# A decoder layer: the cross stage in another order of steps

**Profiler page.** How to read it: one execution, slowest core, us unless ns; L and a number is a source line. 1 busy time by engine, 2 the same in 40 slices (tenths; PEclk the granted TensorE clock), 3 DMA queues, 4 the chain that set the end, 5 groups by cost and what they waited for, 6 DMA issues and landing times.

```text
span 593.1 us, 10105 instructions
## 1 busy us (share of the span) xinstructions
PE 540.4 (91%) x3458; PEld 442.5 (75%) x3459; DVE 262.8 (44%) x579; ACT 181.7 (31%) x339; POOL 114.2 (19%) x174
## 2 busy tenths in 40 slices
PE   7999999999999999999978989588999999999940
PEld 7989899898998989889866766465666767676620
DVE  6363643626345364543458886451222222222246
ACT  4453343433334343343315434012221222122200
POOL 1030210211111120210142365620000000000064
PEclk9999999999999999999999999789999999999985
DMA  9920010201002020078998575410313322100033
GB/s 248 314 91 2 24 65 0 88 0 65 23 0 88 0 87 2 0 168 289 346 349 294 196 267 197 133 64 19 124 45 123 124 70 89 35 24 31 29 106 124
DMA packets 47319, 64.37 MB, mean 109 GB/s; under 512 B 9280, under 2 KB 39616, under 8 KB 46272
## 3 DMA queue, kind: packets, MB, share of 16 engines
q1 hardware_dynamic: 39712, 54.48, 28.9%
q10 hardware_dynamic: 6048, 5.38, 2.9%
q0 software_dynamic: 1536, 4.20, 2.2%
HBM read 36.72 MB, written 22.54 MB: 100 GB/s over the span
## 4 chain that ended last, share of the span: by engine, by line
PE 73%; DVE 10%; issue 9%; POOL 4%; DMA 2%; ACT 1%; DVEq 0%; POOLq 0%; ACTq 0%
PE ps_qkgv L1312 16%; PE ps_qkgv L1079 16%; PE ps_y L1331 9%; PE ps_qkgv L1091 8%; PE ps_y L1128 7%; PE ps_o L1113 4%; PE ps_s L1102 3%; DVE wo_s L789 2%; PE ps_s L1344 2%; PE ps_y L1285 1%; POOL y_got L651 1%; PE ps_y L1190 1%; PE ps_y L1241 1%; POOL x_sorted L628 1%; DVE pT L739 1%
## 5 line engine op out<-in xcount | busy, mean ns | idle before, releaser
L1312 PE MATMUL ps_qkgv<-w,xtT 128*128 x320 | 98.2, 460 | 1.2 <-issue 0.7
L592 POOL TENSOR_TENSOR sq_acc<-sq_acc,o_sq 128x512 f32<-128x512 f32 x32 | 47.2, 1474 | 222.9 <-ACT o_sq L434 216.4
L1312 PEld LDWEIGHTS ps_qkgv<-w,xtT 128*128 128x128 f32 x320 | 59.4, 191 | 31.2 <-issue 1.7
L1079 PE MATMUL ps_qkgv<-xh,w_l 128*128 128x512 f32 x192 | 65.2, 421 | 0.0
L1079 PE MATMUL ps_qkgv<-xh,w_h 128*128 128x512 f32 x192 | 59.5, 391 | 1.4 <-ACT w_h L396 1.4
L1331 PE MATMUL ps_y<-w,hidT 128*128 x240 | 59.1, 388 | 1.1 <-ACT hidT L544 1.1
L1079 PE MATMUL ps_qkgv<-xl,w_h 128*128 128x512 f32 x192 | 60.0, 394 | 0.0
L1017 DVE TENSOR_TENSOR hid<-act_h,ps_qkgv 128x352 f32<-128x352 f32 x40 | 20.9, 521 | 87.9 <-ACT act_h L529 87.9
L739 DVE TENSOR_TENSOR pT<-ps_s,decay 128x512 f32<-128x512 f32 x32 | 22.1, 691 | 67.0 <-PE ps_s L1102 67.0
L1331 PEld LDWEIGHTS ps_y<-w,hidT 128*128 128x128 f32 x240 | 42.5, 190 | 12.3 <-issue 8.0
L1079 PEld LDWEIGHTS ps_qkgv<-xh,w_h 128*128 128x128 f32 x192 | 36.0, 188 | 9.8 <-ACT w_h L396 1.6
(11 more groups left out here) (202 smaller groups left out, 914.1 us busy)
## 6 DMA issues: line engine op xcount, KB each, us to landing
w<-in_w SPq DMA_DIRECT2D x8, 1408.0 KB, 5.9
x_sorted<-zero SPq DMA_DIRECT2D x1, 8192.0 KB, 26.2
y_sorted<-zero SPq DMA_DIRECT2D x1, 8192.0 KB, 51.0
w_raw<-in_wa SPq DMA_DIRECT2D x16, 384.0 KB, 3.6
w<-in_w2a SPq DMA_DIRECT2D x8, 640.0 KB, 3.8
xt_rows<-x_sorted ACTq DMA_DIRECT2D x21, 128.0 KB, 2.0
y_sorted<-y_rows ACTq DMA_DIRECT2D x20, 128.0 KB, 1.8
wv_raw<-in_wv SPq DMA_DIRECT2D x8, 256.0 KB, 2.9
```

Source lines behind the costliest of these rows:

```text
L592: nc.gpsimd.tensor_tensor(half, half, o_sq[s % 2][:, :], ALU.add).then_inc(s_sqa, 1)
L1079: ins = mm(bank[:, :], w[:, k, which, :], x[:, k, toks], start=(i == 0), stop=(i == len(passes) - 1))
L1312: ins = mm(sc_all[:, 2 * c + g, 0:HB], xtT[par][:, k, :], w13[:, bass.ds(at, 1), k, col:col + HB].rearrange("p a n -> p (a n)"), start=(k ...
```

**Starting point.**

| What | Value |
|---|---|
| Median of 3 runs | 596.41 us (595.41 to 600.54) |
| Profiled execution, its time and its span | 594.93 us, 593.1 us |
| TensorE, VectorE, ScalarE, GpSimd busy over the span | 540.4, 262.8, 181.7, 114.2 us |
| From 300 to 320 us: TensorE, VectorE busy, granted clock | 15.43, 13.28 us, 0.91 |
| From 340 to 360 us | 17.51, 16.96 us, 1.00 |
| From 360 to 380 us | 14.87, 10.23 us, 0.98 |
| From 380 to 400 us | 15.32, 9.38 us, 0.77 |

**Task.**

```python
x = _layernorm(x + _L0_attn_ref(x, ...))               # linear attention, 16 heads of 128
x = _layernorm(x + _L0_xattn_ref(x, ctx_512, ctx_512, Wc, bc))
x = _layernorm(x + _L0_ffn_ref(x, Wg, w1, w3, w2))     # 8 experts, 2 for each token

def _L0_xattn_ref(q, k, v, Wc, bc):
    ...
    scores = jnp.einsum('bghsd,bgtd->bghst', qh, kh) * scale
    probs = jax.nn.softmax(scores, axis=-1)
    out = jnp.einsum('bghst,bgtd->bghsd', probs, vh)
    ...
    return out @ Wc.T + bc

def _L0_ffn_ref(hidden_states, Wg, w1, w3, w2):
    ...
    probs = jax.nn.softmax(x @ Wg.T, axis=-1)
    topk_vals, topk_idx = jax.lax.top_k(probs, TOP_K)
    topk_vals = topk_vals / jnp.sum(topk_vals, axis=-1, keepdims=True)
    ...
    for e in range(NUM_EXPERTS):
        h = jax.nn.silu(x @ w1[e].T) * (x @ w3[e].T)
        out = out + combine[:, e:e + 1] * (h @ w2[e].T)
```

**Patch.** The steps of the cross stage are put in another order, with one step more at the end. TensorE begins a step with the value product, whose probabilities it now turns one step earlier; the routing of a tile comes one step later. Both normalisations of the stage go from VectorE to ScalarE, as scale and offset, with the offset made on GpSimd. A row's slot is summed by VectorE in one instruction for each of its two experts, where GpSimd had a product and three halving sums. The largest logits are read from PSUM, without a copy, and the counts take the two choices as they are, without their sum. The three extra products in each step with a value product are gone, and so are the three in each of the two steps ahead of those; now three stand in each of the four steps ahead of the first value product, and eight ahead of the last tile's turn. The rest of the diff renames semaphores and adapts buffers and waits.

```diff
-        CROSS_STEPS = range(-4, TT + 2)
+        CROSS_STEPS = range(-4, TT + 3)
...
+                if has(p + 1):
+                    prob_copy(p + 1, 0)
+                if has(p):
+                    act.wait_ge(s_xot, p + 1)
+                    if p >= 1:
+                        act.wait_ge(s_wcd, p)
+                    nc.scalar.activation(xoT[:, :, :].rearrange("p k t -> p (k t)"),
+                                         ps_x[:, 0:HID], ACT.Copy).then_inc(s_xoT, 1)
+                if has(p + 1):
+                    prob_copy(p + 1, 1)
+                if has(p + 3):
+                    q = p + 3
+                    act.wait_ge(s_r1, q + 1)
+                    nc.scalar.activation(x_rows[:, q, :], acc[:, q, :], ACT.Identity, bias=off1[:, q:q + 1],
+                                         scale=rs1[:, q:q + 1]).then_inc(s_x1, 1)
+                if has(p - 1):
+                    q = p - 1
+                    act.wait_ge(s_r2, q + 1)
+                    nc.scalar.activation(x2[:, q, :], z2[q % 2][:, :], ACT.Identity, bias=off2[:, q:q + 1],
+                                         scale=rs2[:, q:q + 1]).then_inc(s_x2, 1)
+                if has(p + 2):
+                    for f in range(2):
+                        exponentials(p + 2, f)
...
-                nc.gpsimd.tensor_tensor(pos_of[:, q, :, :], pick[:, q, :, :],
-                                        pos[:, q, None, :].to_broadcast([P, 2, E]), ALU.mult
-                                        ).then_inc(s_po2, 1)
-                for n, half in enumerate((4, 2, 1)):
-                    pool.wait_ge(s_po2, 4 * q + n + 1)
-                    nc.gpsimd.tensor_tensor(pos_of[:, q, :, 0:half], pos_of[:, q, :, 0:half],
-                                            pos_of[:, q, :, half:2 * half], ALU.add).then_inc(s_po2, 1)
-                pool.wait_ge(s_po2, 4 * q + 4)
-                nc.gpsimd.tensor_copy(slot_of[:, q, :], pos_of[:, q, :, 0]).then_inc(s_slots, 1)
+                pool.wait_ge(s_pos, 2 * q + 2)
+                nc.gpsimd.tensor_copy(slot_of[:, q, :], slot_f[:, q, :]).then_inc(s_slots, 1)
...
+            def root_and_offset(q, mv, rs, off, eps_and_root, done):
+
+                inv_root(rs[:, q:q + 1], mv[:, q, 1:2], eps_and_root, eps_and_root, 2 * q + 1, eps_ln[:, :])
+                pool.wait_ge(eps_and_root, 2 * q + 2)
+                nc.gpsimd.tensor_scalar(off[:, q:q + 1], mv[:, q, 0:1], rs[:, q:q + 1], -1.0, ALU.mult, ALU.mult
+                                        ).then_inc(done, 1)
+
             for p in CROSS_STEPS:
...
-                if p == TT - 1:
-                    scatter(p - 2)
+                if has(p - 3) and p < TT:
+                    scatter(p - 3)
                 if has(p + 4):
-                    q = p + 4
-                    pool.wait_ge(s_m1, q + 1)
-                    inv_root(rs1[:, q:q + 1], mv1[:, q, 1:2], s_e1, s_r1, q + 1, eps_ln[:, :])
+                    pool.wait_ge(s_m1, p + 5)
+                    root_and_offset(p + 4, mv1, rs1, off1, s_e1, s_r1)
                 if has(p):
                     pool.wait_ge(s_m2, p + 1)
-                    inv_root(rs2[:, p:p + 1], mv2[:, p, 1:2], s_e2, s_r2, p + 1, eps_ln[:, :])
-                if has(p - 2) and p != TT - 1:
-                    scatter(p - 2)
+                    root_and_offset(p, mv2, rs2, off2, s_e2, s_r2)
+                if has(p - 3) and p >= TT:
+                    scatter(p - 3)
...
-                if has(p + 3):
-
-                    q = p + 3
-                    dve.wait_ge(s_r1, q + 1)
-                    nc.vector.tensor_scalar(x_rows[:, q, :], acc[:, q, :], mv1[:, q, 0:1], rs1[:, q:q + 1],
-                                            ALU.subtract, ALU.mult).then_inc(s_x1, 1)
...
-                if has(p - 1):
-                    q = p - 1
-                    dve.wait_ge(s_r2, q + 1)
-                    nc.vector.tensor_scalar(x2[:, q, :], z2[q % 2][:, :], mv2[:, q, 0:1], rs2[:, q:q + 1],
-                                            ALU.subtract, ALU.mult).then_inc(s_x2, 1)
                 if has(p):
 
...
+                if has(p - 3):
+
+                    q = p - 3
                     dve.wait_ge(s_cnt, q + 1)
-                    tt(pos[:, q, :], ps_x1[:, E:2 * E], base[:, :], ALU.add).then_inc(s_pos, 1)
+                    for k in range(2):
+                        nc.vector.tensor_tensor_reduce(out=pos_of[:, q, k, :], in0=ps_x1[:, E:2 * E],
+                                                       in1=pick[:, q, k, :], scale=1.0, scalar=0.0, op0=ALU.mult,
+                                                       op1=ALU.add, accum_out=slot_f[:, q, k:k + 1]).then_inc(s_pos, 1)
                 if has(p + 2):
                     q = p + 2
+                    dve.wait_ge(s_sc, q + 1)
+                    if q >= 1:
+                        dve.wait_ge(s_sub, 2 * q)
+                    tred(pmax[:, :].rearrange("p (r c) -> p r c", r=NR),
+                         sc_all[:, :, 0:2 * P].rearrange("p r (c t) -> p r c t", t=SEQ), AX_X, ALU.max
+                         ).then_inc(s_mx, 1)
...
+                    dve.wait_ge(s_rt, q + 1)
+                    nc.vector.max(best[:, q, :], ps_x1[:, 0:E]).then_inc(s_sort, 1)
+                    dve.wait_ge(s_sort, q + 1)
+                    nc.vector.max_index(best_at[:, q, :], best[:, q, :], ps_x1[:, 0:E]).then_inc(s_at, 1)
+                    dve.wait_ge(s_at, q + 1)
+                    tt(pick[:, q, :, :], numbers[:, None, 0:E].to_broadcast([P, 2, E]),
+                       best_at[:, q, 0:2, None].to_broadcast([P, 2, E]), ALU.is_equal).then_inc(s_pk2, 1)
+                    dve.wait_ge(s_pk2, q + 1)
+                    tt(sofar[:, q + 1, :, :], sofar[:, q, :, :], pick[:, q, :, :], ALU.add).then_inc(s_both, 1)
...
-                    nc.vector.tensor_copy(logit[:, q, :], ps_x1[:, 0:E]).then_inc(s_lg, 1)
...
-                    nc.vector.tensor_copy(chosen[:, q, :], best_at[:, q, 0:2]).then_inc(s_ch, 1)
...
-                    tt(both[:, q, :], pick[:, q, 0, :], pick[:, q, 1, :], ALU.add).then_inc(s_both, 1)
-                    dve.wait_ge(s_both, 2 * q + 1)
-                    tt(sofar[:, q + 1, :], sofar[:, q, :], both[:, q, :], ALU.add).then_inc(s_both, 1)
...
+                if p < 0:
+                    if p == CROSS_STEPS[0]:
+                        pe.wait_ge(s_ya[1], 2 * PAIRS)
+                    keep_busy(3, ps_x[:, 0:HID], ones[:, :], wc[:, 0, :])
...
+                        pe.wait_ge(s_pT[b], p + 1)
+                    for j in range(XH // 2):
+                        f, r = j // NR, j % NR
+                        for b in range(2):
+                            ins = mm(ps_x[b * SEQ:(b + 1) * SEQ, j * VW:(j + 1) * VW],
+                                     probT[f][:, r, b * SEQ:(b + 1) * SEQ],
+                                     v_all[:, 2 * p + b, 2 * f + r // 2, :], start=True, stop=True)
+                    ins.then_inc(s_pvx, 1)
...
+                if has(p - 3):
+
+                    q = p - 3
+                    pe.wait_ge(s_both, q + 1)
+                    pe.wait_ge(s_at, min(q + 1, TT))
+                    if q == TT - 1:
+
+                        pe.wait_ge(s_x2T, TT)
+                        for k in range(2):
+                            ins = mm(ps_s[:, 0:E], ones[:, :], sofar[:, TT, k, :], start=(k == 0), stop=(k == 1))
+                        ins.then_inc(s_tot, 1)
+                    for n, (of, rows) in enumerate(((ones, sofar), (before, pick))):
+                        for k in range(2):
+                            ins = mm(ps_x1[:, E:2 * E], of[:, :], rows[:, q, k, :], start=(n == 0 and k == 0),
+                                     stop=(n == 1 and k == 1))
+                    ins.then_inc(s_cnt, 1)
+                if has(p + 1):
+                    q = p + 1
+
+                    pe.wait_ge(s_pe, q + 1)
+                    pe.wait_ge(s_x1T, min(q + 2, TT))
+                    if p >= 2:
+                        pe.wait_ge(s_x2T, p - 1)
+                    for b in range(2):
+                        turn(ps_pt[b], lambda j: prob[q % 2][:, 8 * b + 2 * j:8 * b + 2 * j + 2, :]
+                             .rearrange("p h t -> p (h t)"), s_pt[b], 4)
...
-                    keep_busy(1, ps_x[:, 0:HID], ones[:, :], wc[:, 0, :])
...
+                    pe.wait_ge(s_xo, p + 1)
+                    turn(ps_x, lambda k: xo[:, k * P:(k + 1) * P], s_xot)
...
-                    keep_busy(1, ps_o[:, 0:HID], ones[:, :], wc[:, 0, :])
...
-                if has(p):
-                    keep_busy(1, ps_s[:, 0:HID], ones[:, :], wc[:, 0, :])
-                elif has(p + 2):
-                    keep_busy(3, ps_s[:, 0:HID], ones[:, :], wc[:, 0, :])
...
+                if has(p + 3):
+                    q = p + 3
+                    pe.wait_ge(s_x1, q + 1)
+                    if has(p + 1):
+                        pe.wait_ge(s_pT[1], p + 2)
+                    elif q >= 1:
```

(108 more changed lines are left out.)

39 lines of the change are left out of this document (removed).

**Effect.** Change in run time: -0.74%.

The kernel after took 591.01 us (median of 15 runs, 588.85 to 596.12) against 595.43 us for the kernel before in the same sessions (15 runs, 594.45 to 600.54): ratio 0.9926, 95% interval 0.9905 to 0.9948, about 4.4 us or 0.7% faster. The profiled executions, 594.93 and 589.93 us, have spans of 593.1 and 588.2 us.

The account below looks back on a forecast made before the run. The prediction took VectorE to set the pace where the change acts; gains of 4.5 us (steps), 3 us (fill) and 1.5 us (tail) gave 596.4 - 9 = 587.4 us. It predicted 588 us, 583 to 595 in 8 of 10 cases.

Parts of the forecast that it names:

- A gain of over 1%: Whole kernel: faster by over 1%, chance 0.73; within 1% had 0.21, slower by over 1% had 0.06.
- fill, first sum to first value product: Ahead of the first value product: ScalarE, no longer VectorE, waits for GpSimd's root; about 3 of 3.8 us goes.
- eight steps, to the last `z`: Cross-stage loop: nearly no gain in full steps, 0.5 to 1.5 us in each outer step, about 4.5 us together.
- tail, to the load of the first expert tile: After the loop: most of a 2.3 us wait goes, about 1 us comes back, net about 1.5 us.
- experts: After the tables: the experts' products start with them, so gains of 4.5, 3 and 1.5 us should reach the end.
- The step that VectorE sets the pace: Steady stretch of the cross stage: VectorE bounds it, working 17.0 of 20 us; the change saves it 1.05 us net per step.
- the hole in front of the slots: VectorE, each step: the slots wait for four count matmuls, a new hole of about 0.8 us.
- The step with everything in it: Loop steps that hold every part: nearly no gain expected.
- the first three: First three of the eight steps: a gain of 0.5 to 1.5 us each.
- The rival of the falling clock: Middle steps: without three fillers each, TensorE's clock falls to 1.2 GHz, giving 608 us; slower by over 1% had chance 0.06.
- The wait of 2.3 us behind a scatter: Tail: GpSimd turned to the last variance, ready at 376.98, only at 379.32; most of these 2.3 us was to go.

**Why the prediction came out as it did.**

The forecast was 588 us, 583 to 595; the kernel took 591.0, 4.4 us less than before instead of 9. The side and the range were right. A gain of over 1% had been called the likeliest case, and that was wrong. Term by term, from the two profiles:

| Term | Forecast | Profile |
|---|---|---|
| fill, first sum to first value product | -3 | -2.59 (15.16 to 12.57 us) |
| eight steps, to the last `z` | -4.5 | -4.14 (55.12 to 50.98 us) |
| tail, to the load of the first expert tile | -1.5 | -0.13 (16.50 to 16.37 us) |
| end of the attention stage | 0 | +1.58 |
| experts | 0 | +0.38 |

**The main cause of the gain** is the pair of new order and relieved VectorE; neither alone shows a gain. With the normalisations on ScalarE alone, in the old order, the kernel took 597.5 us, 1.0015 of before: there the normalised rows were turned ahead of the value product, so they stayed on the loop wherever they were made. In that profile the fill also lost 2.2 us, at a clock of 0.51, so the order isn't all of it. With everything else of the change and the normalisations back on VectorE it took 596.0 us, 0.9986 (0.9953 to 1.0019), and a middle step 7.22 us instead of 6.74. In its five runs of twelve with a mean clock of 0.968 or more it took 593.5 to 594.7 us; the other seven were longer, so part of what the order gives went to the clock. Together the two gave 0.9926. The small savings of the change, the logits without a copy and the slots summed in one instruction, weren't tried by themselves.

**The step that VectorE sets the pace** was half true. VectorE was busy for 17.0 of 20 us, but the old loop passed through TensorE as well; the run with the normalisations moved alone shows it, with a period of 7.63 instead of 7.96 us for 0.8 us less on VectorE. In the new order the sentence holds until `z`, where the clock is full: the hole in front of the slots, forecast at 0.8 us, was 0.89. That the eight steps came out near the forecast is in part luck. The step with everything in it was to gain nearly nothing, and it took 8.97 us instead of 7.96, 8.21 with the clock kept up; the first three, forecast at 0.5 to 1.5 us each, gained 0.4, 1.8 and 1.3.

**The rival of the falling clock** was real: without the extra products TensorE would pause more, and its lower clock would make 608 us. Without its three extra products a step the old order took 604.3 us; with the normalisations moved as well it took 606.2, at a granted clock of 0.66 from 330 to 360 us. The new order needs these products less, but it paid a part: two steps of 8.97 and 7.37 us took 8.21 and 6.69, at a clock of 1.00, with two extra products a step behind the projection and none in the tail. That is about 1.4 us, for which the sum had no term. Of the 15 runs of the kernel after, nine took 588.9 to 591.4 us at a mean clock of 0.968 to 0.971, and six 593.7 to 596.1 at 0.957 to 0.964. The Trainium skill says in "TensorE: Matmul & The Clock Gate", section "What's actually happening", that idleness puts the clock to half and activity releases it; the windows of the cross stage agree, where TensorE was busy for 16.2 of the 20 us ahead of the fall, and for 18.5 in the kernel before, which kept 1.00. It doesn't follow that extra products pay. Three a step put back into the new order brought the clock to 1.00 and the time to 594.5 us: they stood on TensorE's way to the next value product, and a step took 7.15 us instead of 6.74. Two, both behind the projection, left that step at 6.74 and gained nothing that the median shows (589.06 us, against 588.65 without them).

**The tail was mis-sized.** The forecast took 1.5 us off it, and it got 0.13 shorter. The wait of 2.3 us behind a scatter did go. But the eight extra products hold the last turn from 373.75 to 376.17, 2.4 us; the forecast had put them, the offset and the later step together at 1 us. Taking them out shortened the way from the variance to the turn from 4.34 to 2.02 us and lengthened the rest from 10.93 to 12.50, at the lower clock, so the tail got 0.75 us shorter in all; the kernel then took 588.65 us.

**The end of the attention stage** was in no term. Up to 301.6 us both profiles run the same products at the same pace; from 302 to 304 the clock is 1.00 before and 0.52 after. The profiles of the twelve other kernels fall into the same two groups: six have 1.00 there and reach the first sum at 305.39 to 305.87 us, six have 0.50 to 0.71 and reach it at 306.70 to 307.12. Both groups hold kernels of the old order and of the new one, so the 1.6 us doesn't follow from the change; with one profile each, it stays open how often it comes.

**The experts**, put at nothing, took 0.38 us more. They aren't as steady as that looks: over all fourteen profiles the stretch from the first tile's load to the end took 200.7 to 204.8 us, with the same code. In the three longest the clock from 400 to 420 us was 0.85 to 0.91; in the kernels before and after it was 1.00.

**What to carry to other kernels.**

Ask of each instruction not how busy its engine is but whether the loop passes through it; taking 0.8 us from the busiest engine showed no gain while its result was turned ahead of the next product, and in the new order undoing it cost the gain (0.9986 instead of 0.9926). In a loop through two engines, put what is needed for the next turn of the loop first and the rest behind it on both: with the slot sums moved back, the router product behind the projection and the choice behind the sum, and without the tail's extra products, this kernel took 586.6 us, 0.9837 of before. Extra products that keep a clock up are paid for where they stand: look first for places where the engine waits anyway, and measure the two sides, the clock and the delay, apart; here even such places gained nothing that a median shows. Before a microsecond is put down to an edit, look whether it lies in a stretch that the edit touches.

**What the runs showed of the hardware.**

The same products, with the same work before them, ran at 1.00 in the profile of the kernel before (first row) and at 0.52 in that of the kernel after (second row):

```profile
302.00:304.00 2.00, 2.00 (x19) 2.00 (x18) 0.67 (x1) 0.00 (x0) 1.91 (x2) 1.00 1.05 353
...
302.00:304.00 2.00, 2.00 (x12) 2.00 (x11) 0.03 (x1) 0.00 (x0) 1.83 (x2) 0.52 1.04 348
```

From 300 to 302 us TensorE was busy throughout in both, at 1.00, so no idle time right ahead of the fall explains it. Over fourteen profiles it came seven times, so one profile doesn't settle a microsecond that hangs on the clock.

An Identity on ScalarE with scale and offset from memory takes 0.60 us for 128x256 values, a Copy with neither 0.38. The Trainium skill, "ScalarE: Activation LUTs", section "What ACT_TABLE_LOAD costs", puts each such operand at about 93 ns, which makes 0.19 us for two. The traces' 0.22 us is near that; the Copy reads PSUM and the Identity SBUF, so the operands needn't be all of the difference. VectorE's tensor_scalar does the same work in 0.41 us.

The sum of products in one VectorE instruction shows as two in the profile, 0.16 us and 0.08 us for reading the accumulator.
